# A gated-linear-attention block with a binary FFN: chunk 1's input on ScalarE's DMA queue and its root in pairs

## What was changed

The third and fourth piece of x (chunk 1) are loaded on ScalarE's queue as its first two transfers, ahead of `attn_norm_w`, Wgk1 and Wgk2; Wv and Wg take their places on SyncE's queue. Chunk 1's root, and its scaling, are done in two pairs of tiles, as chunk 0's, with one pair of chunk 2's squares ahead of each scaling. The counts of the semaphores follow. The zero products on TensorE go from one of 128 columns, one of 128 and two of 64 to two of 128, one of 64 and three of 64. The second transpose of y in the later part moves behind one `gate_up`.

```diff
--- before.py
+++ after.py
@@ -247,7 +247,7 @@
         steps2 = [(c, 0, TC) for c in range(NC - 1)] + [(NC - 1, t, t + 1) for t in range(TC)]
 
 
-        x_parts = [(0, TB), (TB, TC)] + [(c * TC, (c + 1) * TC) for c in range(1, NC)]
+        x_parts = [(i, i + TB) for i in range(0, 2 * TC, TB)] + [(c * TC, (c + 1) * TC) for c in range(2, NC)]
 
         def in_bank(g):
             return steps2[g][1] >= TB
@@ -260,8 +260,8 @@
             ov = out.rearrange("b (t p) d -> p (b t) d", p=P)
             sp.dma_start(xs[:, tiles(0), :], xv[:, tiles(0), :]).then_inc(x_in[0], 16)
             sp.dma_start(xs[:, tiles(1), :], xv[:, tiles(1), :]).then_inc(x_in[1], 16)
-            sp.dma_start(xs[:, tiles(2), :], xv[:, tiles(2), :]).then_inc(x_in[2], 16)
-            sp.dma_start(xs[:, tiles(3), :], xv[:, tiles(3), :]).then_inc(x_in[3], 16)
+            sp.dma_start(w_vz[:, 0:DV], Wv).then_inc(v_w_in, 16)
+            sp.dma_start(w_g[:, :], Wg).then_inc(g_w_in, 16)
             for b in range(4, NB):
                 sp.dma_start(xs[:, tiles(b), :], xv[:, tiles(b), :]).then_inc(x_in[b], 16)
             sp.dma_start(z_bias[:, :], bgk2.partition_broadcast(P)).then_inc(z_bias_in, 16)
@@ -397,10 +397,12 @@
         @block.tensor
         def _(pe):
             def turn_x(c):
-                pe.wait_ge(S["xh_dve"], c + 2)
+                pe.wait_ge(S["xh_dve"], c + 2 if c == 1 else c + 3)
                 if c >= 2:
                     pe.wait_ge(S["xT_ok"], c)
                 for t in range(TC):
+                    if c == 1 and t == TB:
+                        pe.wait_ge(S["xh_dve"], c + 3)
                     ins = pe.transpose(xT_ps(c)[:, cols(t)], xh[:, c * TC + t, :], ident[:, :])
                 ins.then_inc(S["xT_pe"], 1)
 
@@ -686,13 +688,13 @@
             pe.wait_ge(S["ident_ok"], 1)
             pe.wait_ge(gk1_w_in, 16)
             pe.transpose(bank(6)[0:R, 0:P], gk1_in[:, :], ident[:, :]).then_inc(S["gk1T_ps"], 1)
-            keep_busy(1)
+            keep_busy(2)
             pe.wait_ge(S["gk1T_ok"], 1)
             pe.wait_ge(gk2_w_in, 16)
             pe.matmul(bank(6)[:, 0:DK], gk1T[:, :], gk2_in[:, :], start=True, stop=True).then_inc(S["gkw_ps"], 1)
-            keep_busy(1)
+            keep_busy(1, half)
             turn_x0(0)
-            keep_busy(2, half)
+            keep_busy(3, half)
             turn_x0(1)
             project_vz(0, 0, TB)
             project_g(0)
@@ -753,9 +755,9 @@
                     turn_y(0)
                 if n == 3 * NI:
                     turn_bin2()
+                gate_up(n)
                 if n == 3 * NI + 1:
                     turn_y(1)
-                gate_up(n)
             down(NC * NI - 2)
             hidden(0)
             hidden(1)
@@ -778,6 +780,10 @@
         @block.scalar
         def _(act):
             nc.scalar.preload_act_table_set("silu_and_others")
+
+            xv = x.rearrange("b (t p) d -> p (b t) d", p=P)
+            act.dma_start(xs[:, tiles(2), :], xv[:, tiles(2), :]).then_inc(x_in[2], 16)
+            act.dma_start(xs[:, tiles(3), :], xv[:, tiles(3), :]).then_inc(x_in[3], 16)
             act.dma_start(anw[:, :], attn_norm_w.rearrange("(p a) -> p a", a=1)).then_inc(anw_in, 16)
             act.dma_start(gk1_in[:, :], Wgk1).then_inc(gk1_w_in, 16)
             act.dma_start(gk2_in[:, :], Wgk2).then_inc(gk2_w_in, 16)
@@ -788,8 +794,6 @@
 
             act.wait_ge(S["warm_ok"], 1)
             zero_att(0)
-            act.dma_start(w_vz[:, 0:DV], Wv).then_inc(v_w_in, 16)
-            act.dma_start(w_g[:, :], Wg).then_inc(g_w_in, 16)
 
 
             def copy_xT0(a):
@@ -1023,12 +1027,12 @@
                         dve.wait_ge(x_in[i // TB], 16)
                     ins = dve.tensor_tensor_reduce(xh[:, i, :], xs[:, i, :], xs[:, i, :], 1.0 / D, RMS_EPS, ALU.mult,
                                                    ALU.add, x_ve[:, i:i + 1])
-                if c == 0 or z == TC:
+                if c <= 1 or z == TC:
                     ins.then_inc(S["xve_ok"], 1)
 
             def scale_x(c, a, z):
 
-                dve.wait_ge(S["xrs_ok"], 1 + a // TB if c == 0 else c + 2)
+                dve.wait_ge(S["xrs_ok"], 2 * c + 1 + a // TB if c <= 1 else c + 3)
                 i, e = c * TC + a, c * TC + z
                 dve.tensor_tensor(xh[:, i:e, :], xs[:, i:e, :],
                                   x_rs[:, i:e].unsqueeze(2).to_broadcast([P, e - i, D]), ALU.mult)\
@@ -1154,8 +1158,10 @@
             scale_x(0, 0, TB)
             squares_x(1, TB, TC)
             scale_x(0, TB, TC)
-            squares_x(2, 0, TC)
-            scale_x(1, 0, TC)
+            squares_x(2, 0, TB)
+            scale_x(1, 0, TB)
+            squares_x(2, TB, TC)
+            scale_x(1, TB, TC)
             squares_x(3, 0, TC)
             scale_x(2, 0, TC)
             scale_x(3, 0, TC)
```

## The computation

```python
h = x * rsqrt(mean(x*x, -1) + 1e-6) * attn_norm_w
q, k, v = h @ Wq, h @ Wk, h @ Wv
glog = log_sigmoid(h @ Wgk1 @ Wgk2 + bgk2) / 16
o = gla_chunk(q, k, v, glog, heads=4)
o = rms(o, gnorm_w) * silu(h @ Wg)
x2 = o @ Wo + x
n = rms(x2, mlp_norm_w)
a = x2 + (silu(n @ W_gate) * (n @ W_up)) @ W_down
y = layernorm(x + a)
out = layernorm(y + gelu(y @ bin(w1).T + b1) @ bin(w2).T + b2)   # bin(w) = mean|w| * sign(w)
```

## The kernel as it stood

| what | value |
|---|---|
| median of 3 runs | 109.5 us (109.39 to 109.79) |
| the profiled execution's own time | 109.99 us |
| its span | 108.2 us |
| TensorE (PE) busy | 102.6 us, 95% of the span |
| VectorE (DVE) busy | 75.8 us, 70% |
| ScalarE (ACT) busy | 65.0 us, 60% |
| GpSimd (POOL) busy | 44.7 us, 41% |
| shares in the chain that ended last | PE 83%, POOL 4%, DVE 4%, DMA 3% |
| granted TensorE clock, mean | 0.996 of full speed |

### Its profile

How to read it: one execution, slowest core, us unless ns; L and a number is a source line. 1 busy time by engine, 2 the same in 40 slices (tenths; PEclk the granted TensorE clock), 3 DMA queues, 4 the chain that set the end, 5 groups by cost and what they waited for, 6 DMA issues and landing times.

```text
span 108.2 us, 2341 instructions
## 1 busy us (share of the span) xinstructions
PE 102.6 (95%) x805; PEld 78.3 (72%) x805; DVE 75.8 (70%) x255; ACT 65.0 (60%) x126; POOL 44.7 (41%) x79
## 2 busy tenths in 40 slices
PE   5989999999999999999999999999999999999950
PEld 5867389586868787845486667467689999999940
DVE  2586729898287787639856964788788475656892
ACT  6344887876475797889653361426486656555360
POOL 6769220015051417301999455045046463030470
PEclk9999999999999999999999999999999999999998
DMA  2977352002102000000000000000000000303006
GB/s 51 263 168 213 76 137 70 12 6 49 42 13 49 3 6 0 0 0 0 6 3 0 0 0 6 0 3 0 0 0 0 0 0 6 97 0 97 0 10 184
DMA packets 9146, 4.25 MB, mean 39 GB/s; under 512 B 3376, under 2 KB 8688, under 8 KB 9136
## 3 DMA queue, kind: packets, MB, share of 16 engines
q1 hardware_dynamic: 8384, 3.91, 14.0%
q10 hardware_dynamic: 752, 0.21, 1.0%
HBM read 2.67 MB, written 1.05 MB: 34 GB/s over the span
## 4 chain that ended last, share of the span: by engine, by line
PE 83%; POOL 4%; DVE 4%; DMA 3%; SPq 1%; issue 1%; POOLq 1%; DVEq 0%
PE banks L619 10%; PE banks L658 10%; PE banks L584 10%; PE banks L592 6%; PE banks L491 4%; POOL x_rs L326 4%; PE banks L514 4%; PE banks L433 4%; PE banks L450 4%; PE banks L542 4%; PE banks L644 3%; PE banks L646 3%; DMA xs<-_attn_hidden_states_dram 3%; PE banks L532 3%; PE banks L462 3%; PE banks L522 2%
## 5 line engine op out<-in xcount | busy, mean ns | idle before, releaser
L921 ACT ACTIVATE hid<-banks,b_col,alpha 128x512 f32<-128x512 f32 x16 | 12.2, 776 | 7.6 <-PE banks L646 7.6
L337 POOL TENSOR_SCALAR_AFFINE_SELECT att<-att 128x256 f32<-128x256 f32 x16 | 6.3, 420 | 21.7 <-ACT att L839 21.7
L658 PEld LDWEIGHTS banks<-bin2T,hid 128*128 128x128 f32 x96 | 12.4, 191 | 0.9
L658 PE MATMUL banks<-bin2T,hid 128*128 128x128 f32 x96 | 12.6, 275 | 0.0
L619 PEld LDWEIGHTS banks<-w_down,act_T 128*128 128x128 f32 x64 | 8.2, 191 | 4.1 <-issue 4.0
L389 POOL TENSOR_TENSOR ln_rs<-ln_ve,minus_half 128x1 f32<-128x1 f32 (+1 forms) x7 | 5.3, 753 | 11.9 <-DVE ln_ve L1276 11.8
L886 ACT ACTIVATE gate_s<-banks 128x512 f32<-128x512 f32 x8 | 4.7, 596 | 8.2 <-PE banks L584 8.2
L385 POOL TENSOR_TENSOR k_up<-qk,b_row 128x128 f32<-128x128 f32 x16 | 7.0, 467 | 5.7 <-DVE qk L1248 5.7
L619 PE MATMUL banks<-w_down,act_T 128*128 128x128 f32 x64 | 8.6, 278 | 0.0
L584 PE MATMUL banks<-nT,gu_in 128*128 128x512 f32 x16 | 8.2, 593 | 0.0
L592 PE MATMUL banks<-nT,gu_in 128*128 128x512 f32 x16 | 8.2, 592 | 0.0
(11 more groups left out here) (151 smaller groups left out, 252.6 us busy)
## 6 DMA issues: line engine op xcount, KB each, us to landing
xs<-_attn_hidden_states_dram SPq DMA_DIRECT2D x8, 128.0 KB, 3.5
out_dram<-xh SPq DMA_DIRECT2D x3, 256.0 KB, 2.3
w_in<-in_L_ffn_w_dram SPq DMA_DIRECT2D x2, 256.0 KB, 3.2
k_up<-qk SPq DMA_DIRECT2D x12, 32.0 KB, 2.0
out_dram<-xh SPq DMA_DIRECT2D x3, 64.0 KB, 1.8
gu_in<-in_L_attn_W_gate_dram SPq DMA_DIRECT2D x1, 176.0 KB, 3.2
gu_in<-in_L_attn_W_up_dram SPq DMA_DIRECT2D x1, 176.0 KB, 3.2
w_down<-in_L_attn_W_down_dram SPq DMA_DIRECT2D x2, 64.0 KB, 2.0
```

The source lines that it names most:

```text
L337: ins = pool.affine_select(out=part, in_=part, compare_op=ALU.is_ge, fill=0.0, base=0, pattern=[[0, TB], [1, P]], channel_multiplier=-1)
L658: ins = pe.matmul(ffn_ps(c, t), hid[:, n % 4, cols(t)], bin2T[:, j, :], start=(j == 0 and t == 0), stop=(j == NF - 1), skip_group_check=True)
L921: act.activation(hid[:, n % 4, :], hid_ps[n % 3], ACT.Gelu, bias=b1_col[:, j:j + 1], scale=alpha1[:, j:j + 1]).then_inc(S["hid_ok"], 1)
```

## Expected

The prediction took TensorE from chunk 3's transposes at 11.69 us to set the end, these waiting behind GpSimd's three roots. Its sum was 109.5 - 0.1 = 109.4 us, range 108.8 to 110.0 us.

## On the chip

Run time went up by 3.7%.

The kernel after takes 113.67 us (113.49 to 114.25) against 109.65 us for the kernel before on the same chip: a ratio of 1.0367, 95% interval 1.0317 to 1.0417, or 4.0 us slower. The forecast was 109.4 us with a range to 110.0 us.

The account below looks back on a forecast made before the run.

Parts of the forecast that it names:

- The end is set by TensorE once chunk 3's transposes start, and the loss must come before them.: TensorE from chunk 3's transposes at 11.69 us: hardly a gap after them, so only how much earlier they start counts.
- The load of chunk 1's tiles comes earlier, chunk 2's root still starts near 7.7 us, and the input of chunk 3 is ready 0.05 to 0.3 us sooner.: Input side: load about 1 us ahead, VectorE's 0.41 us wait gone, later roots untouched; chunk 3's transposes likeliest 0.1 us earlier.
- Wgk1's transpose moves to about 5.2 us.: TensorE's front: Wgk1 issued about 1 us later than at 1.26 us, so its transpose moves from 4.18 us.
- TensorE's slack before 11.69 us takes up the shift.: TensorE before chunk 3's transposes: slack should absorb Wgk1's later transpose and x's first transposes some 0.8 us later.
- The zeros fill waits.: TensorE's zero products: claimed to fill waits only; no term of their own in the sum.
- The strongest way to slower is a first piece of x and small weights 0.7 us late, 110.1 us.: Start: four pieces of x share transfers, pushing GpSimd's roots and TensorE's first products; 110.1 us; chance of slower overall 0.22.

## Afterwards

### Why the prediction was wrong

**The main cause.** The change puts two pieces of x, 128 KB each, ahead of the 8 KB of Wgk1 on one queue. Wgk1 landed at 5.82 us and not at 4.1 us, TensorE stood 1.50 us for it, and from there to 13.4 us its products took twice as long as later ones of the same form: 1.28 us and then 0.65 us for two tiles of Wv products, 1.71 us and then 0.86 us for a Wg product. With four more products of zeros at the front, which fill this wait and change nothing behind it, the same list started at the same moment (5.95 us) and reached the last two Wg products 3.33 us sooner; the time fell from 113.67 to 110.95 us, its ratio to the kernel before from 1.0367 to 1.0071 (1.0030 to 1.0112). So about 3.3 of the 4.0 us is TensorE at half speed, and some 0.7 us is the late weight beyond TensorE's slack, with whatever the rest of the change costs. Turning the order on that queue, small weights first, gave a ratio of 1.0057 (0.9998 to 1.0117) with all else of the change in place; half of its ten executions took 109.9 to 110.5 us, half 111.35 to 111.6 us.

**Which clock that is.** In the changed kernel with the earlier number of zeros between the weights and the transposes, the profile has the granted clock at 0.50 over 8.0 to 10.5 us, and there the Wv products took 1.28 us; with the clock at 1.00 they took 0.65 us. That is TensorE at 1.2 and at 2.4 GHz. The changed kernel shows the same 1.28 us, though its profile has the granted clock at 1.00 there; that it is the same lower clock is read from the durations. TensorE starts at this speed: with the eleven zero products at the front, each of which shows as two passes, the 22 passes took 0.215 us each, and four of the same passes behind the transpose of Wgk1 took 0.11 us each. The Trainium skill (TensorE: Matmul & The Clock Gate, "What's actually happening") puts it that "the default state is throttled, and activity releases the throttle"; these passes, slow at first and twice as fast later, agree. In the changed kernel the wait did not slow TensorE down; it was at half speed before the wait (14 passes in 3.35 us, 0.24 us each), and the higher speed came only at 13.4 us.

**Step by step.**

- *The end is set by TensorE once chunk 3's transposes start, and the loss must come before them.* Right: of 3.9 us between the spans, 4.02 us stand at the Wg products right behind these transposes.
- *The load of chunk 1's tiles comes earlier, chunk 2's root still starts near 7.7 us, and the input of chunk 3 is ready 0.05 to 0.3 us sooner.* Right in kind and low in size: the root started at 7.68 us, VectorE's wait for that load went from 0.41 us to none, and the last scaling came 0.53 us sooner (10.42 against 10.95 us). The part that the forecast lacked is chunk 2's root, held to be untouched at 1.53 us, which took 1.12 us. It bought nothing, as TensorE was 5 us away from using it.
- *Wgk1's transpose moves to about 5.2 us.* The first mis-sized term. I added the 1 us of the later issue and kept the flight. Issue moved from 1.26 to 2.37 us, and the flight grew from about 2.8 us to 3.45 us; the transpose came at 5.93 us. The Trainium skill (DMA: Bandwidth & Descriptors, "Queues, rings and completion order") says that a transfer's semaphore increment lands only after every earlier write from that DMA engine. The longer flight behind 256 KB agrees with it; with the small weights put first the flight was 2.7 us.
- *TensorE's slack before 11.69 us takes up the shift.* Wrong also at the higher clock. With the wait filled, the list from Wgk1's transpose to the last two Wg products took 7.09 us (5.95 to 13.04 us); before, 8.10 us lay between the two (4.25 to 12.35 us). So the slack was about 1.0 us, against a shift of 1.7 us; the 0.7 us between them stayed on the path. Not all of it is the weight's: the list holds two zero products more than before, and in that trace its six zero products took 1.43 us, 0.24 us each, so that by estimate up to 0.5 us of the 0.7 us is theirs.
- *The zeros fill waits.* This is the step that failed most. I took TensorE's speed as given and a wait on TensorE as nothing but lost time. The zeros at the front are what has TensorE at work while it waits; they ended at 4.45 us, Wgk1 came 1.37 us later, and the price was not this wait but the half speed behind it, a term that the forecast did not have: 3.3 us. With the zeros of the kernel before cut from seven to three, and nothing else changed, the time rose to 111.65 us (ratio 1.0143).
- *The strongest way to slower is a first piece of x and small weights 0.7 us late, 110.1 us.* The right transfer was named, with a price that held no loss of speed: Wgk1 landed 1.7 us late, not 0.7 us, and that led to 4.0 us. The first piece of x was not late at all: its squares started at 3.28 us, against 3.65 us before.

**What stays open.** No run settles what decides the moment at which TensorE speeds up. With the small weights first there was no wait for Wgk1 and yet, in the traced execution, half speed until past 10 us, with TensorE at work without a gap since 1.10 us; with the wait made alone in the kernel before, half speed ended by 9.3 us in the traced execution; in the changed kernel at 13.4 us. A filled wait brought the higher clock early in both traces of kernels that had it, and ten timed executions of the better one lay within 0.6 us; that work at the front secures it is not shown. How much the added zeros cost of themselves is not settled either: taking them out of the changed kernel gave 111.98 us, but in that trace the products just behind the wait ran fast, before the zeros could matter.

### What to carry to other kernels

Where TensorE is the bottleneck, price a wait at its front twice: its length beyond the slack, and the time for which the work behind it may run at half speed, here at most 0.7 us and 3.3 us. Before a large transfer is put ahead of small ones on a queue, look for who reads the small ones first, and count both the later issue and the longer flight. If a wait at the start moves, the work that was sized to fill it has to move with it: filling it with four more products of zeros took the ratio from 1.0367 to 1.0071.

### What the runs showed of the hardware

- The granted clock's column can read 1.00 where TensorE runs at half speed: over 8.0 to 10.5 us it reads 1.00 in the changed kernel and 0.50 in the changed kernel with the old number of zeros between weights and transposes, and the Wv products take 1.28 us in both. The durations of one operation at two places are the surer sign.
- TensorE's speed can differ between traces that share the instructions up to that point: of these same two kernels, with one list to 6.3 us, the changed one took 0.37 us for Wgk1's transpose at 5.96 us, the other 0.28 us at 5.99 us; the products of Wgk1 with Wgk2 behind it took 0.61 and 0.43 us.
- TensorE can stay at half speed though it works without a gap: with the small weights first it worked from 1.10 us on, and the Wv products at 8.78 us took 1.28 us.
- A transfer of 8 KB took 2.7 to 2.9 us from issue to landing with only one small transfer ahead of it on its queue, and 3.45 us behind two of 128 KB.
